# Two preparations in a decoder kernel, each put into one block: a latent attention's by halves, a biased attention's as a whole

**Trace summary.** One profiled execution on the slowest core, in us unless ns is written; L12 is line 12 of the kernel. 1 busy time (PEld: TensorE's weight loads), 2 busy tenths in 40 slices (PEclk: granted clock), 3 DMA queues, 4 the chain that ended last, 5 costly groups with the idle time before them and its releaser, 6 DMA issues. The chain is left out here.

```text
span 1506.8 us, 29274 instructions
## 1 busy us (share of the span) xinstructions
PE 1308.7 (87%) x12212; PEld 1002.6 (67%) x12235; DVE 790.2 (52%) x1491; ACT 588.9 (39%) x1067; POOL 416.4 (28%) x346
## 2 busy tenths in 40 slices
PE   6879989979989979899979889999779578969988
PEld 3468985559957667788747667888755234557555
DVE  5734465553272633433528556888245547943543
ACT  4612224483534653334412521223324333641551
POOL 0063302034730000445320105443011219921100
PEclk9979999989989999999978889999889789989999
DMA  4000003054041001000090060000044210000000
GB/s 107 0 2 4 3 4 113 1 118 96 1 130 60 2 1 32 1 0 1 1 263 31 21 216 1 1 1 2 1 162 154 73 19 1 2 1 29 2 1 28
DMA packets 75266, 63.56 MB, mean 42 GB/s; under 512 B 21240, under 2 KB 73152, under 8 KB 75008
## 3 DMA queue, kind: packets, MB, share of 16 engines
q1 hardware_dynamic: 72320, 58.90, 13.7%
q0 software_dynamic: 768, 2.10, 0.4%
q10 hardware_dynamic: 2048, 0.70, 0.2%
HBM read 53.29 MB, written 8.39 MB: 41 GB/s over the span
## 5 line engine op out<-in xcount | busy, mean ns | idle before, releaser
L1796 PE MATMUL ps<-rounded 128*128 128x512 f32 x384 | 92.9, 398 | 5.9 <-DVE work L1928 5.3
L1482 POOL TENSOR_TENSOR work<-weights,work 32x512 f32<-32x512 f32 x64 | 85.9, 1342 | 17.9 <-DVE work L1469 14.0
L1264 POOL TENSOR_TENSOR fixed<-fixed,cross 128x768 f32<-128x768 f32 x32 | 58.8, 1838 | 110.7 <-DVE cross L1213 110.7
L1796 PEld LDWEIGHTS ps<-rounded 128*128 128x128 f32 x384 | 72.2, 191 | 24.6 <-issue 6.3
L1178 PE MATMUL ps<-rounded 128*128 128x256 f32 x576 | 79.5, 294 | 6.8 <-DVE rounded L1232 4.1
L1827 POOL TENSOR_TENSOR rounded<-weights,rounded 128x256 fp32r<-128x256 f32 x32 | 23.6, 757 | 205.3 <-ACT rounded L1845 205.3
L1178 PEld LDWEIGHTS ps<-rounded 128*128 128x128 f32 x576 | 73.3, 197 | 10.2 <-DVE rounded L1232 4.4
L211 PE MATMUL ps<-fixed 128*128 128x128 f32 x160 | 35.8, 352 | 46.7 <-ACT fixed L199 28.3
L211 PEld LDWEIGHTS ps<-fixed 128*128 128x128 f32 x160 | 20.6, 169 | 60.1 <-issue 33.0
L716 DVE TENSOR_TENSOR fixed<-fixed,ps 128x512 f32<-128x512 f32 x12 | 8.2, 687 | 99.2 <-PE ps L632 99.2
L1928 DVE TENSOR_TENSOR work<-work,ps 128x512 f32<-128x512 f32 x32 | 22.0, 687 | 68.4 <-ACT work L1862 66.3
(11 more groups left out here) (472 smaller groups left out, 3239.8 us busy)
## 6 DMA issues: line engine op xcount, KB each, us to landing
weights<-in_L_ffn_masksT SPq DMA_DIRECT2D x32, 256.0 KB, 6.3
weights<-in_L_ffn_fc_w SPq DMA_DIRECT2D x16, 256.0 KB
weights<-in_L_xattn_Wq SPq DMA_DIRECT2D x2, 2048.0 KB, 9.9
weights<-in_L_xattn_WoT SPq DMA_DIRECT2D x2, 2048.0 KB, 10.2
sorted_in<-work SPq DMA_DIRECT2D x1, 3072.0 KB, 10.6
work<-sorted_in SPq DMA_DIRECT2D x12, 256.0 KB, 3.0
sorted_out<-work SPq DMA_DIRECT2D x12, 256.0 KB, 2.1
weights<-in_L_ffn_Wg SPq DMA_DIRECT2D x8, 256.0 KB, 6.1
```

The costliest lines, as they stand in the source:

```text
L1264: nc.gpsimd.tensor_tensor(ro[:, v % 2, :, :], ro[:, v % 2, :, :], sn, ALU.add).then_inc(s["roped"], 1)
L1482: last = nc.gpsimd.tensor_tensor(qb[64 + 32 * half:96 + 32 * half, 2 * (u % 2) + e, tok], cs[made, v % 2, :], sn[made, v % 2, :], ALU.add)
L1796: last = nc.tensor.matmul(ps[:, 2 * (n % 2) + i, :], a[:, q % 2, i, c, :], b[:, c, half * BANK:(half + 1) * BANK], start=c == 0 and part = ...
```

**Starting point.**

- time, median of 3: 1505.15 us (1503.67 to 1508.03)
- the profiled execution: its time, its span: 1509.29 us, 1506.8 us
- granted TensorE clock, mean of the span: 0.927 of full speed
- TensorE matmul (PE) busy: 1308.7 us, 87%
- VectorE (DVE) busy: 790.2 us, 52%
- ScalarE (ACT) busy: 588.9 us, 39%
- GpSimd (POOL) busy: 416.4 us, 28%

**Computes.**

```python
def L2_attn(x, Wq, bq, Wk, bk, Wv, bv, Wo, bo):        # D = 16
    q = einsum('btc,hcd->bhtd', x, Wq) + bq[None, :, None, :]
    k = einsum('btc,hcd->bhtd', x, Wk) + bk[None, :, None, :]
    v = einsum('btc,hcd->bhtd', x, Wv) + bv[None, :, None, :]
    scores = einsum('bhtd,bhsd->bhts', q, k) * D ** (-0.5)
    probs = softmax(scores + causal, axis=-1)
    y = einsum('bhts,bhsd->bhtd', probs, v)
    return y.transpose(0, 2, 1, 3).reshape(Bn, Tn, H * D) @ Wo + bo

def L3_attn(x, Wq_a, q_norm_w, Wq_b, Wk_rope, Wkv_a, kv_norm_w, Wkv_b, Wo):
    q = rmsnorm(x @ Wq_a, q_norm_w) @ Wq_b             # latent of 192, then 16 heads of 128 + 64
    kv = rmsnorm(x @ Wkv_a, kv_norm_w) @ Wkv_b         # latent of 64
    k_rot = apply_rope((x @ Wk_rope)[:, :, None, :])   # 64, shared by the heads
    ...                                                # rope on q's last 64, scores, causal softmax
    return o.reshape(B, T, H * D_V) @ Wo
```

**Change tried.**

`L2_attn`: the two blocks become one. TensorE goes on from the key projection to the value projection, with a wait for the queries' copies before each half of the banks; the scores wait for the key copies. GpSimd zeroes the value tile before it adds the output bias to x.

`L3_attn`: the first two blocks become one. Norm, root and second writes go by halves of four tiles. The first half's turned queries and keys are copied out by ScalarE, the second half's by VectorE (`copied`); the value copies are split between the two (`values`). The banks of the turned tiles change, and the ten matmuls of `hold` go to bank 7.

```diff
@@ -1329,7 +1329,27 @@
     sq = qb[:, 1, 0:192]
     kr = qb[:, 2, :].rearrange("p (a d) -> p a d", d=DH)
 
-    with k.stage("sorted", "lat", "sq", "mean", "std", "rstd", "qn", "km", "kvn", "kra", "krb") as (block, s):
+    lat = qb[0:64, 3, :]
+    with k.stage("sorted", "lat", "sq", "mean", "std", "rstd", "qn", "dup", "kvn", "kra", "krb", "vzero", "t_qn", "t_km", "c_qn", "c_km",
+                 "c_lat", "t_kv", "kvs") as (block, s):
+        def copied(eng, scaled, copy, g):
+            eng.wait_ge(s["t_qn"], g + 1)
+            for a in range(2):
+                ins = scaled(qnT[:, a, g * BANK:(g + 1) * BANK], ps[:, 4 * g + a, :], (w.qw, w.qw_low)[a][:, 1:2])
+            ins.then_inc(s["c_qn"], 1)
+            eng.wait_ge(s["t_km"], g + 1)
+            copy(kk[:, g * BANK:(g + 1) * BANK], ps[:, 4 * g + 2, :]).then_inc(s["c_km"], 1)
+            for jp in range(2):
+                ins = copy(lat[:, (2 * g + jp) * 256:(2 * g + jp + 1) * 256].rearrange("p (b j t) -> p b j t", b=2, j=2),
+                           ps[0:64, 4 * g + 2, jp * 256:(jp + 1) * 256].rearrange("p (j b t) -> p b j t", j=2, b=2))
+            ins.then_inc(s["c_lat"], 1)
+
+        def values(eng, copy, jj):
+            rows = slice(64 * jj, 64 * jj + 64)
+            eng.wait_ge(s["t_kv"], 1)
+            eng.wait_ge(s["vzero"], 1)
+            copy(kvt[rows, :, jj, :], ps[rows, 3, :].rearrange("p (n d) -> p n d", d=DH)).then_inc(s["kvs"], 1)
+
         @block.tensor
         def _(pe):
             pe.wait_ge(w.sem, w.loaded)
@@ -1338,6 +1358,22 @@
                     last = nc.tensor.matmul(ps[:, j, 0:384], k.hT[:, c, j * P:(j + 1) * P], w.all[:, c, :],
                                             start=c == 0, stop=c == KC - 1)
                 last.then_inc(s["lat"], 1)
+            for g in range(2):
+                pe.wait_ge(s["krb"], g + 1)
+                pe.wait_ge(s["kvn"], 4 * g + 4)
+                pe.wait_ge(s["dup"], 4 * g + 4)
+                for a in range(2):
+                    for i in range(4):
+                        last = nc.tensor.transpose(ps[:, 4 * g + a, i * P:(i + 1) * P], qn[:, 4 * g + i, a * P:a * P + P], k.ident)
+                last.then_inc(s["t_qn"], 1)
+                for i in range(4):
+                    last = nc.tensor.transpose(ps[:, 4 * g + 2, i * P:(i + 1) * P], km[:, 4 * g + i, :], k.ident)
+                last.then_inc(s["t_km"], 1)
+            hold(k, 7, 10)
+            pe.wait_ge(s["c_lat"], 2)
+            for n in range(8):
+                last = nc.tensor.transpose(ps[:, 3, n * DH:(n + 1) * DH], lat[:, n * P:(n + 1) * P], k.ident[0:64, 0:64])
+            last.then_inc(s["t_kv"], 1)
 
         @block.gpsimd
         def _(pool):
@@ -1348,88 +1384,66 @@
                 for e in range(2):
                     for n in range(2):
                         nc.gpsimd.tensor_copy(to[:, :, n, e, :], of[:, :, e, n, :]).then_inc(s["sorted"], 1)
+            nc.gpsimd.memset(kvt, 0.0).then_inc(s["vzero"], 1)
 
         @block.scalar
         def _(act):
-            for j in range(NT):
+            def squares(j):
                 act.wait_ge(s["lat"], j + 1)
                 if j:
                     act.wait_ge(s["sq"], 2 * j)
                 nc.scalar.activation(sq, ps[:, j, 0:192], ACT.Square, accum_out=ss[:, 0, j:j + 1]).then_inc(s["sq"], 1)
                 act.wait_ge(s["sq"], 2 * j + 1)
                 nc.scalar.activation(sq[:, 0:64], ps[:, j, 192:256], ACT.Square, accum_out=ss[:, 1, j:j + 1]).then_inc(s["sq"], 1)
-            act.wait_ge(s["mean"], 2)
-            nc.scalar.activation(rstd, ss, ACT.Sqrt).then_inc(s["std"], 1)
-            for j in range(NT):
+
+            def root(g):
+                act.wait_ge(s["mean"], 2 * g + 2)
+                nc.scalar.activation(rstd[:, :, 4 * g:4 * g + 4], ss[:, :, 4 * g:4 * g + 4], ACT.Sqrt).then_inc(s["std"], 1)
+
+            def again(j):
                 act.wait_ge(s["kvn"], j + 1)
                 nc.scalar.activation(qn[:, j, P:D].rearrange("p (e d) -> p e d", e=2), bc(ps[:, j, P:192], 1, 2), ACT.Copy,
-                                     scale=ss[:, 0, j:j + 1]).then_inc(s["qn"], 1)
+                                     scale=ss[:, 0, j:j + 1]).then_inc(s["dup"], 1)
+
+            for j in range(5):
+                squares(j)
+            root(0)
+            squares(5)
+            again(0)
+            again(1)
+            squares(6)
+            again(2)
+            again(3)
+            squares(7)
+            root(1)
+            copied(act, lambda to, of, by: nc.scalar.activation(to, of, ACT.Copy, scale=by), nc.scalar.copy, 0)
+            for j in range(4, NT):
+                again(j)
+            values(act, nc.scalar.copy, 0)
 
         @block.vector
         def _(dve):
-            dve.wait_ge(s["lat"], NT)
-            dve.wait_ge(s["sq"], 2 * NT)
-
             dve.wait_ge(w.sem, w.loaded)
-            krv = kr[:, 0:8, :]
-            nc.vector.tensor_tensor(km[:, :, 64:128], ps[:, :, 256:320], bc(w.rope[:, 0, :], 1, NT), ALU.mult).then_inc(s["kra"], 1)
...
             for g in range(2):
-                for i in range(4):
-                    j = 4 * g + i
...
+                own = slice(4 * g, 4 * g + 4)
+                dve.wait_ge(s["lat"], 4 * g + 4)
+                dve.wait_ge(s["sq"], 8 * g + 8)
+                krv = kr[:, own, :]
+                nc.vector.tensor_tensor(km[:, own, 64:128], ps[:, own, 256:320], bc(w.rope[:, 0, :], 1, 4), ALU.mult).then_inc(s["kra"], 1)
+                nc.vector.tensor_tensor(krv, ps[:, own, 320:384], bc(w.rope[:, 1, :], 1, 4), ALU.mult).then_inc(s["kra"], 1)
+                for n, size in ((0, 192), (1, 64)):
+                    nc.vector.tensor_scalar(ss[:, n, own], ss[:, n, own], 1.0 / size, EPS, ALU.mult, ALU.add).then_inc(s["mean"], 1)
+                dve.wait_ge(s["kra"], 2 * g + 2)
+                nc.vector.tensor_tensor(km[:, own, 64:128], km[:, own, 64:128], krv, ALU.add).then_inc(s["krb"], 1)
+                dve.wait_ge(s["std"], g + 1)
+                nc.vector.reciprocal(ss[:, :, own], rstd[:, :, own]).then_inc(s["rstd"], 1)
+                dve.wait_ge(s["rstd"], g + 1)
+                for j in range(4 * g, 4 * g + 4):
+                    nc.vector.tensor_scalar(qn[:, j, 0:P], ps[:, j, 0:P], ss[:, 0, j:j + 1], None, ALU.mult).then_inc(s["qn"], 1)
+                    nc.vector.scalar_tensor_tensor(km[:, j, 0:64], ps[:, j, 192:256], ss[:, 1, j:j + 1], w.kw,
+                                                   ALU.mult, ALU.mult).then_inc(s["kvn"], 1)
+            copied(dve, lambda to, of, by: nc.vector.tensor_scalar(to, of, by, None, ALU.mult), nc.vector.tensor_copy, 1)
+            values(dve, nc.vector.tensor_copy, 1)
 
     w.region.at = w.mark
     t = Latent(w.region, w.region, kk, kvt, w.pm, Region(k.h.rearrange("p j d -> p (j d)"), NT * D))
@@ -2306,7 +2320,15 @@
     yT = k.work.take(KC, TOK)
     pr, pT = k.work.take(2, 16, SEQ), k.work.take(2, NT, P)
     mx, sm, rs = k.work.take(2, 16), k.work.take(2, 16), k.work.take(2, 16)
-    with k.stage("bk", "qk", "copied", "xb") as (block, s):
+    blank = k.work.take(D)
+    with k.stage("bk", "qk", "queries", "keys", "xb", "v", "vzero", "vals", "scored", "maxed", "centred", "expd", "summed", "recip", "probs", "turned", "copied", "pv",
+                 "yT", "out", "added", "blank", "cleared", *NORM_SEMS) as (block, s):
+        @block.sync
+        def _(sp):
+            sp.wait_ge(s["blank"], 1)
+            sp.dma_start(k.sorted_in.rearrange("(b p) d -> p b d", p=P), bc(blank, 1, TILES)).then_inc(s["cleared"], 16)
+            sp.wait_ge(s["cleared"], 16)
+
         @block.tensor
         def _(pe):
             pe.wait_ge(w.sem, w.loaded)
@@ -2317,44 +2339,9 @@
                             last = nc.tensor.matmul(ps[:, 4 * i + 2 * m + half, :], t[:, c, m * P:(m + 1) * P],
                                                     k.hT[:, c, half * BANK:(half + 1) * BANK], start=c == 0, stop=c == KC - 1)
                     last.then_inc(s["qk"], 1)
-
-        @block.gpsimd
...
             for b in range(BATCH):
+                if b % 8 == 0:
+                    pe.wait_ge(s["queries"], b // 8 + 1)
                 for g in range(2):
                     for c in range(KC):
                         last = nc.tensor.matmul(ps[64 * g:64 * g + 64, b // 4, (b % 4) * P:(b % 4 + 1) * P],
@@ -2368,6 +2355,7 @@
                 at = 6 * (u % 2)
                 if u == 0:
                     pe.wait_ge(s["vals"], 4)
+                    pe.wait_ge(s["keys"], 4)
                 elif u >= 2:
                     pe.wait_ge(s["centred"], u - 1)
                 rows = slice(32 * i, 32 * i + 32)
@@ -2423,6 +2411,8 @@
         @block.gpsimd
         def _(pool):
             nc.gpsimd.memset(vblk, 0.0).then_inc(s["vzero"], 1)
+            pool.wait_ge(w.sem, w.loaded)
+            nc.gpsimd.tensor_tensor(x, x, bc(w.bo, 1, NT), ALU.add).then_inc(s["xb"], 1)
```

(20 more changed lines are left out.)

**After the run.** The edit saved 1.1% of the run time.

With the change the kernel takes 1489.92 us (1487.06 to 1492.98), against 1506.59 us for the kernel before in the runs timed together: ratio 0.9885, 95% interval [0.9848, 0.9922], which is 17.3 us less (11.7 to 22.9). The ratios in this document are estimates from all the runs, and not the quotients of the two medians that stand beside them. The forecast was 1492.2 us.

A forecast was written before the change was run, and what follows sets the result against it. Both places were taken as chains of short steps between engines, TensorE mostly waiting, so the last wait's end counts. 9.5 us (biased) plus 3.5 us (latent) made 13 us, giving 1492.2 us, 8 in 10 between 1487.0 and 1498.5.

The forecast's parts named there:

- 10.6 us in the argument: Biased attention: without the 7.9 us boundary and with value quarters about 2.7 us faster, the scores start some 10.6 us earlier.
- 9.5 in the sum: Biased attention: the 9.5 us counted toward the forecast total, from scores starting some 10.6 us earlier.
- 4 us in the argument: Latent attention: with the norm by halves, the heads start at about 1230 instead of 1234.00, 4 us sooner.
- 3.5 in the sum: Latent attention: the 3.5 us counted, between 4 us and the 2 us if the ten holding matmuls run at half clock.
- the second half's path: Latent attention: second half's norm, copies, second writes, transposes, copies and value turn remain; transposes start at 1223.3, heads about 1230.
- ScalarE's second writes: Latent attention, second half's path: four second writes priced at 0.44 us each, from 3.52 us over 8.
- ScalarE's five copies: Latent attention, second half's path: five copies out of PSUM, estimated at about 2.5 us.
- The caution about the clock: Latent attention: if the ten holding matmuls run at half clock, the heads come 2 us sooner instead of 4.
- The way to the other side: Idle TensorE falls to 1.2 GHz, second half passes 1226, first loops behind both places run at half clock: 1506 us; slower: 0.02.

**Why the prediction was right.**

**The main cause.** The kernel became 17.3 us faster (11.7 to 22.9) because two serial preparations lost waits. 10.7 us (6.8 to 14.6) come from the biased attention's part, measured alone at 0.9929, and 3.5 us (0.8 to 6.0) from the latent attention's part, measured alone at 0.9977. The two add up to 14.2 us, inside the interval of the whole. In the traces the two places became 10.4 and 5.8 us shorter.

**The biased attention: 10.6 us in the argument, 9.5 in the sum, 10.4 in the trace, 10.7 in time.** The argument read two things from the trace before: the value projection stood behind a boundary of 7.88 us, and then ran its first half slowly. Both steps held. The gap went, and the value projection took 7.26 us against 9.70, with the granted clock at 1.00 where its first half had been at 0.50. The prediction did not say why the boundary was long, and the runs show it: SyncE was still issuing the next stage's loads. Kept in two blocks, but with these loads issued later, the gap fell to 2.64 us and the time by 4.7 us (2.7 to 6.6). So 5.2 of the 10.4 us were SyncE's, 2.7 the wait for the last key copy and the boundary, and 2.4 the clock, of which 0.8 came with the shorter idleness already (8.90 us).

**The latent attention: 4 us in the argument, 3.5 in the sum, 5.8 or 4.2 in the traces, 3.5 in time.** The mechanism was right, and the second half's path was sized too long. It put the second half's transposes 7.15 us after the projections (1223.3 - 1216.15), and they came at 5.4 us; from them to the heads it allowed 6.7 us, and 6.7 us it was. The 1.8 us lie in three terms. ScalarE's second writes were taken at 0.44 us, as 3.52 us over eight, and so at 1.76 us for four; but in those eight ScalarE waited for VectorE, whose pair of norms took 0.45 us. With their inputs ready, four took 1.14 us, 0.29 each, and the transposes began 1.3 us after the first of them. ScalarE's five copies were put at 2.5 us, for which no row was named; 2.1 us passed from their start to the second writes. That left 2.9 us for the last squares, the means and the second root, which the prediction did not divide; they took 2.0 us. That 3.5 us were counted and 3.5 us measured is luck: the traces show more, and the kernel with both parts took 6.4 us less than the one with the biased attention's part alone (1489.92 and 1496.35 us, not timed together).

**What made the latent part's gain.** The first half's norm under the projections: in one block without halves the stretch to the heads was 16.07 us against 17.85, with halves 12.10, and with halves but every copy of turned tiles on VectorE 11.79. So the block alone is worth 1.8 us, the halves (with the value copies shared) about 4, and ScalarE's share of the first half's copies nothing. The shared value copies are 0.7 us of it: from the value turn to the heads it was 1.76 us and not 2.45. Each of these is one trace. In the four traces with one block the value turn began right behind the ten holding matmuls, 0.3 to 1.9 us after the copies were done: there the transposes and the holding matmuls set the path, and the copies had room.

**The caution about the clock was right in kind.** The prediction allowed 2 us less if the ten holding matmuls ran at half clock. In the run with this part alone they did: 4.01 us at a granted clock of 0.57 against 2.45 us, and the stretch to the heads was 13.66 and not 12.10 us. That took 1.6 of the 5.8 us and left 4.2. The Trainium skill, page "TensorE: Matmul & The Clock Gate", Part 1, says that the number of slow matmuls at a start differs between runs of one kernel. These two traces, of two kernels with the same instructions in this stage, agree in kind, though these matmuls stood behind slow transposes and not at a kernel's start.

**The way to the other side came in part.** The prediction feared that TensorE, idle between the two halves, would fall to 1.2 GHz, that the second half would come late, and that the first loops behind both places would run at half clock. The first happened: after 3.69 us of idleness the second half's transposes ran at a granted clock of 0.50 and took 2.8 us, where the first half's took 1.5 us at 1.00. It was no loss against before, where the second group of transposes took 2.6 us at 0.55. The second half did not come late, and the loops behind did not lose: the first 3 us of the heads ran at 1.00, as before, and the first 4 us behind the first scores at 0.71 against 0.70.

**What was chance.** The two profiled spans differ by 18.4 us, 2.2 more than the two places. The stretch between the two stages took 410.9 us before and 407.0 after, but 407.6 with either part alone; the latent projections took 13.54 and 12.2 us, but 11.97 where their code was that of before. So neither needs the change; why they vary is not shown.

**What stays open.** With the latent part alone the times lay between 1497.09 and 1507.76 us, and the profiled execution was the fastest of them, so that 3.5 us is a loose figure. The 1.6 us of the holding matmuls does not explain a spread of 10 us. The spread goes with TensorE's mean granted clock: four times of 1497.09 to 1499.80 us had 0.930 or 0.931, six of 1504.96 to 1507.76 us had 0.924 to 0.926. At 0.930 or 0.931 the kernel before took 1504.73 to 1505.45 us, 5 to 8 us more. In which stage the six lost their clock, and whether the latent part's change has to do with it, no trace here tells.

**What to carry to other kernels.**

A block ends when its last engine ends, and an engine that only issues transfers counts: compare the end of the issuing queue with the start of the next block before calling a boundary cheap or dear (here it was 5.2 us). Price an instruction from a place where it did not wait: a mean over a group that is paced by another engine is that engine's price. Where a chain of norms follows a row of matmuls, cut it so that the first half runs under the matmuls; sharing copies among engines pays where the copying engine ends last (the value copies, 0.7 us), and not where something else does (the first half's copies, nothing).

**What the hardware showed that was not expected.**

Issuing 27 loads kept SyncE busy from 755.42 to 779.88 us, 24.5 us, with single issues between 0.38 and 2.62 us, while the DMA engines moved 248 GB/s over the same stretch. After only 2.64 us of idleness the value projection started slowly (3.7 us at a granted clock of 0.54), where without idleness it ran at 1.00 throughout.
